# Gate weights copied into their PSUM bank by ScalarE and VectorE instead of two matmuls, and the early order of ScalarE's work

### Which function is being tuned?

```python
# D=128 features, hidden 256, E=8 experts, 1024 tokens, 64 choices (k) a token
h = relu(einsum('edi,bsi->bsed', proj_in, x))
o = einsum('eid,bsed->bsei', proj_out, h)
onehot = one_hot(ensembles, E)
gate = einsum('bks,bkse->bse', weights, onehot)   # sum over k of the weights whose choice is e
x = x + einsum('bsei,bse->bsi', o, gate)
...
```

### What was edited?

The two products with the identity that brought `chl` to PSUM are gone, and the rounding of the identity with them. For the first half of the tokens ScalarE copies rows 0 to 63 straight from the loaded weights, unrounded, and VectorE writes the rest of rows 64 to 127 into the bank. For the second half ScalarE copies all rows of `chl`, after chunk 15. On VectorE the mask of expert 0 goes from ahead of `hl` of chunk 1 to behind it, and the mask of expert 1 from behind chunk 1 to behind chunk 2. On ScalarE the roundings of experts 3 and 4 go one chunk later, and each gate copy goes behind the next chunk's `hh`. The transposes that spread `rstd` go one chunk later on TensorE.

```diff
@@ ScalarE
+            def show_choices(h):
+                if h == 0:
+                    act.wait_ge(cw_in[0], 16)
+                    src, rows = cw, slice(0, P // 2)
+                else:
+                    act.wait_ge(chl_ready, HALVES)
+                    act.wait_ge(mask_ready, E)
+                    src, rows = chl, slice(0, P)
+                nc.scalar.activation(chl_ps[rows, :], half(src, h)[rows, :], ACT.Copy).then_inc(chl_shown, 1)
...
-            act.wait_ge(ident_ready, 1)
-            nc.scalar.activation(ident_r[:, :], ident[:, :], ACT.Copy).then_inc(ident_rounded, 1)
             hi_second_expert(1)
+            show_choices(0)
             for m in range(M):
...
                 hi_hidden(m)
+                if m == CH * E - 1:
+                    show_choices(1)
...
                 if m % CH:
-                    if n >= 1:
-                        gate_copy(n - 1)
                     if E - 1 <= n < E + 2:
                         float_ffn(n + 1 - E)
-                    if n == 0:
-                        hi_expert(3)
+                    if n == 1:
+                        hi_expert(4)
                 else:
-                    if n == 0:
-                        hi_expert(2)
+                    if n >= 2:
+                        gate_copy(n - 2)
+                    if n < 2:
+                        hi_expert(n + 2)
                     elif n + 3 < E:
                         hi_expert(n + 3)
...
+            gate_copy(STEPS - 2)
             gate_copy(STEPS - 1)
@@ VectorE
             def hi_routing(h):
                 dve.wait_ge(cw_in[h], 16)
-                nc.vector.tensor_copy(half(chl, h), half(cw, h)).then_inc(chi_ready, 1)
+                nc.vector.tensor_copy(half(chl, h)[P // 2:P, :], half(cw, h)[P // 2:P, :]).then_inc(chi_ready, 1)
 
             def lo_routing(h):
                 dve.wait_ge(chi_ready, h + 1)
-                low = half(chl, h)[P // 2:P, :]
-                nc.vector.tensor_tensor(low, half(cw, h)[P // 2:P, :], low.bitcast(f32),
-                                        ALU.subtract).then_inc(chl_ready, 1)
+                dve.wait_ge(chl_shown, h + 1)
+                nc.vector.tensor_tensor(chl_ps[P // 2:P, :], half(cw, h)[P // 2:P, :],
+                                        half(chl, h)[P // 2:P, :].bitcast(f32), ALU.subtract).then_inc(chl_ready, 1)
...
                 if m == 0:
                     lo_routing(0)
-                    mask(0)
-                if m % CH:
+                if m in (1, 2):
+                    mask(m - 1)
+                if m % CH and m > 1:
                     if m < M - 1 and m // CH + 1 != MASK_BY_POOL:
                         mask(m // CH + 1)
@@ TensorE
-            def show_choices(h):
-                pe.wait_ge(ident_rounded, 1)
-                pe.wait_ge(chl_ready, h + 1)
-                if h > 0:
-                    pe.wait_ge(mask_ready, E)
-                nc.tensor.matmul(chl_ps[:, :], ident_r[:, :], half(chl, h),
-                                 start=True, stop=True).then_inc(chl_shown, 1)
...
-                if m == 2 * E + 2:
+                if m == 2 * E + 3:
                     spread_rstd()
...
-                if m == CH + 1:
-                    show_choices(0)
-                if m == CH * E + 1:
-                    show_choices(1)
```

More of the change, by code:

```diff
@@ L95, in xattn_ffn_program @@
         ident = sb("ident", [P, P])
-        ident_r = sb("ident_r", [P, P], f32r)
         centre = sb("centre", [P, P])
@@ L169, in xattn_ffn_program @@
         chl_ready = sem("chl_ready")
-        ident_rounded = sem("ident_rounded")
         chl_shown = sem("chl_shown")
@@ L613, in mask @@
                     dve.wait_ge(chl_shown, h + 1)
+                    dve.wait_ge(chl_ready, h + 1)
                 if n >= MR:
```

### What did one profiled run look like?

The page is one execution under the profiler, slowest core; times in us unless marked ns, Lnnn a source line. Parts: engine busy times, 40 slices in busy tenths (PEclk is TensorE's granted clock), DMA queues, the critical chain, the costliest instruction groups (busy, mean ns, idle before and its releaser), DMA issues.

```text
span 76.0 us, 1264 instructions
## 1 busy us (share of the span) xinstructions
PE 70.7 (93%) x365; PEld 59.1 (78%) x365; DVE 59.7 (79%) x136; ACT 50.0 (66%) x110; POOL 51.5 (68%) x58
## 2 busy tenths in 40 slices
PE   3999977999999999989999999999999999999960
PEld 2778536888888888858887888888889998899950
DVE  0107969999999998775589999998799797477780
ACT  1627757955997929573887545699773548899810
POOL 5334989219997549599967664878967568577800
PEclk9999999999999999999999999999999999999999
DMA  0998999940000000000000000000000000000224
GB/s 9 276 331 270 305 337 403 421 163 1 0 0 0 0 0 13 4 0 0 0 0 0 0 0 0 9 0 4 0 0 0 0 0 0 0 9 0 69 69 138
DMA packets 3462, 5.38 MB, mean 71 GB/s; under 512 B 384, under 2 KB 1664, under 8 KB 3456
## 3 DMA queue, kind: packets, MB, share of 16 engines
q1 hardware_dynamic: 3168, 5.05, 19.2%
q10 hardware_dynamic: 288, 0.26, 1.1%
HBM read 4.78 MB, written 0.52 MB: 70 GB/s over the span
## 4 chain that ended last, share of the span: by engine, by line
PE 84%; DVE 6%; issue 3%; POOL 2%; ACT 2%; POOLq 0%; DVEq 0%
PE hid L808 12%; PE hid L812 11%; PE hid L809 11%; PE outp L812 10%; PE outp L808 10%; PE outp L809 10%; PE gate_ps L804 5%; PE outp L737 4%; DVE hl L623 3%; PE tr_ps L764 2%; POOL rstd L341 1%; PE chl_ps L808 1%; PE chl_ps L812 1%; PE tr_ps L746 1%; PE gate_ps L746 1%
## 5 line engine op out<-in xcount | busy, mean ns | idle before, releaser
L623 DVE SCALAR_TENSOR_TENSOR hl<-hid,hh 128x512 fp32r<-128x512 f32 x32 | 21.7, 681 | 3.4 <-ACT hh L471 3.4
L356 POOL TENSOR_TENSOR acc<-acc,gated 128x512 f32<-128x512 f32 (+1 forms) x14 | 17.4, 1241 | 7.4 <-DVE gated L634 7.3
L471 ACT ACTIVATE hh<-hid 128x512 fp32r<-128x512 f32 x32 | 19.0, 597 | 1.5 <-PE hid L812 1.1
L465 ACT ACTIVATE gbc<-gate_ps 128x512 f32<-128x512 f32 x16 | 9.6, 602 | 11.6 <-PE gate_ps L804 11.6
L808 PE MATMUL hid<-nh,weh 128*128 128x512 f32 x30 | 12.3, 411 | 1.0 <-DVE hl L623 1.0
L812 PE MATMUL outp<-hl,weh 128*128 128x512 f32 (+1 forms) x32 | 12.3, 383 | 0.0
L808 PE MATMUL outp<-hh,weh 128*128 128x512 f32 (+1 forms) x32 | 12.3, 383 | 0.0
L809 PE MATMUL outp<-hh,wel 128*128 128x512 f32 (+1 forms) x32 | 12.2, 383 | 0.0
L812 PE MATMUL hid<-nl,weh 128*128 128x512 f32 x30 | 11.7, 390 | 0.0
L809 PE MATMUL hid<-nh,wel 128*128 128x512 f32 x30 | 11.7, 389 | 0.0
L616 DVE SCALAR_TENSOR_TENSOR msk<-ids,chl_ps 128x512 fp32r<-128x512 int32 x15 | 10.2, 678 | 0.7 <-PE chl_ps L790 0.7
(11 more groups left out here) (110 smaller groups left out, 151.4 us busy)
## 6 DMA issues: line engine op xcount, KB each, us to landing
we<-w_experts SPq DMA_DIRECT2D x6, 256.0 KB, 6.8
wf<-w_ffn SPq DMA_DIRECT2D x1, 576.0 KB, 7.5
cw<-ctx_kt SPq DMA_DIRECT2D x2, 256.0 KB, 5.4
ids<-ids_kt SPq DMA_DIRECT2D x2, 256.0 KB, 5.7
xt<-x_tok SPq DMA_DIRECT2D x2, 256.0 KB, 6.7
out_feat<-res SPq DMA_DIRECT2D x4, 128.0 KB, 1.7
we<-w_experts ACTq DMA_DIRECT2D x2, 128.0 KB, 3.0
xf<-x_feat SPq DMA_DIRECT2D x2, 128.0 KB, 2.6
```

Source lines behind the costliest of these rows:

```text
L356: nc.gpsimd.tensor_tensor(a, before, gated[:, n % 2, c], ALU.add).then_inc(acc_done, 1)
L465: nc.scalar.activation(gbc[:, n % 2, :], gate_ps[:, :], ACT.Copy).then_inc(gbc_ready, 1)
L471: nc.scalar.activation(hh[:, m % HR, :], hid[m % HB][:, :], ACT.Relu).then_inc(hh_ready, 1)
L623: nc.vector.scalar_tensor_tensor(out=hl[:, m % HR, :], in0=hid[m % HB][:, :], scalar=0.0, in1=hh[:, m % HR, :].bitcast(f32), op0=ALU.max, ...
```

### How fast was the old version?

| | value |
|---|---|
| time, median of three runs | 77.77 us |
| time of the profiled execution | 77.83 us |
| span of the profiled execution | 76.0 us |
| TensorE busy (matmuls) | 70.7 us, 93% |
| VectorE busy | 59.7 us, 79% |
| GpSimd busy | 51.5 us, 68% |
| ScalarE busy | 50.0 us, 66% |
| granted TensorE clock | 1.0 of full speed |
| TensorE's share of the chain that ended last | 84% |

### What was expected?

The prediction took TensorE to bound the kernel from about 12.7 us to the end of the experts. It summed 0.9 + 0.23 + 0.48 = 1.6 us, from 77.77 to 76.2 us, with a range of 75.8 to 77.0.

### Did it help?

The edit saved 1.6% of the run time.

The changed kernel takes 76.54 us (median of four runs, 76.44 to 76.64) against 77.73 us before (77.64 to 77.87): a ratio of 0.9843 with a 95% interval of 0.9817 to 0.9868, 1.2 us less. The span of the profiled execution went from 76.0 to 74.7 us, its time from 77.83 to 76.59 us. In what follows two executions, one each of two experiments, at 77.95 and 77.98 us, are left out as disturbed: the others of the same kernels lie 1.3 us lower.

What follows compares the result with a forecast made beforehand.

Steps and rivals of the forecast that it cites:

- The front term: At the start, chunk 4's first product begins near 11.0 us instead of 11.89: 0.9 us gained, that product's own slot included.
- ScalarE's copy ahead of the first `hh`: At the start, the copy can delay the first `hh` by some 0.2 us, hidden behind GpSimd's work on expert 2's weights.
- The slot and the gap: Second `chl` product's slot from 32.41 to 33.09 us: 0.23 us gained; idle before the `rstd` transposes at 33.80 closes: 0.48 us.
- what it loses in front it never gets back: From about 12.7 us to the experts' end TensorE starts a matmul every 0.23 us, so time taken from its stream counts.
- GpSimd's bound: The rest of expert 2's weights on GpSimd, 9.13 to 10.87 us, left alone by the change; chunk 4 starts near 11.0.

### Why was the prediction right, and where its sum was too large?

**The main cause is that VectorE no longer waits for TensorE's product in the middle of its queue, and the new order alone is enough for that.** As forecast, the bank that chunk 4 writes was held until `hl` of chunk 1 was made, which stood on VectorE behind a mask that waited 0.72 us for a product. With the order of VectorE and ScalarE alone changed and both products kept, the kernel took 76.73 us against 77.74, 1.0 us less of the 1.2 us that the whole change gave, and chunk 4 started at 10.95 instead of 11.89 us. With both products gone and only the mask of expert 0 put back in front, the kernel took 76.34 us, so nothing was lost that the runs resolve: the mask had nothing left to wait for. So the product's place in TensorE's stream at the start was not the cost, but VectorE's wait for it. Not run was the kernel with the products gone and all of the old order kept.

**The front term** was forecast at 0.9 us and measured 0.86 at the start of chunk 4, ended by GpSimd's `wel` of expert 2 as said (it ran to 10.97 us instead of 10.87). ScalarE's copy ahead of the first `hh` was to delay it by some 0.2 us. `hh` came at 7.77 instead of 7.41 us, but the first products were slow in that execution. In the changed kernel with the mask put first, whose first products were not, it came right behind the copy at 7.46, so the copy itself cost 0.05 us there.

**The slot and the gap**, that is the second product's place in the stream and the idle time ahead of the `rstd` transposes, were forecast at 0.23 and 0.48 us and measured 0.24 (TensorE from 0.74 to 0.98 us ahead) and 0.52 (to 1.50) at the place. Seven matmuls stand in the added chunk, 1.59 us from 32.34 to 33.93, and not six; the gap closes with either. But the two were not worth their 0.71 us. With the order alone TensorE reached chunk 23 at 40.83 us and in the changed kernel at 40.49, 0.34 earlier, and the times are 0.2 us apart. In the changed kernel with the transposes of `rstd` put back the time was 76.47 us, no loss that the runs resolve.

**The step that failed is "what it loses in front it never gets back"**, that is, that TensorE bounds the kernel from 12.7 us to the end of the experts and keeps every gain. The terms add up to 1.6 us, TensorE was 1.50 us ahead at 36 us, and 1.32 arrived at the last expert. The time came out 1.2 us lower instead of 1.6. That step treats TensorE as the only bound. A second chain runs beside TensorE's with almost no slack: VectorE's queue, then GpSimd's gated sums, its mask, and the sum with x, for which TensorE waits at chunk 23. Its rows in the changed kernel, GpSimd from 30 to 40 us, and TensorE's at chunk 23:

```profile
30.45 1.30 POOL L354 TENSOR_TENSOR acc<-acc,gated 128x512 f32<-128x512 f32 x1 [0.34 <-DVE gated L647]
31.70 1.03 POOL L339 TENSOR_TENSOR rstd<-veps,neg_half 128x4 f32<-128x4 f32 x1
32.71 1.51 POOL L323 TENSOR_SCALAR named<-ids 128x512 f32<-128x512 int32 x1
34.30 1.30 POOL L326 TENSOR_TENSOR msk<-chl,named 128x512 fp32r<-128x512 f32 x1
35.56 2.67 POOL L354 TENSOR_TENSOR acc<-acc,gated 128x512 f32<-128x512 f32 x2
39.03 1.31 POOL L358 TENSOR_TENSOR acc<-scaled,xf 128x512 f32<-128x512 f32 x1 [0.81 <-DVE scaled L653]
...
40.06 0.39 PE L817 MATMUL outp<-hl,weh 128*128 128x512 f32 x1
40.49 0.63 PE L795 MATMUL tr_ps<-ident,acc 128*128 128x128 f32 x4
```

From the first of these sums on the trace names no idle time of GpSimd until it hands over to VectorE and takes the sum with x. From the start of the first row to the start of the last it takes 8.58 us, and 8.57 to 8.60 in the traces of all six experiments, whether only the order was changed, the `rstd` transposes were moved, the mask put first, ScalarE's order put back or a subtraction split. Only the kernel before took 9.01, with a wait of 0.52 us for a gated output in it; the order alone removed that wait, and so did the later `rstd` transposes alone. The transposes then start 0.15 us after the sum's end, at 40.49 us, where TensorE could have had them at 40.29 (40.06 + 0.23). In the kernel before they could have been at 41.80 (41.57 + 0.23) and stood at 41.93, so the wait was there already, 0.13 us, under the size at which the list of waits names one.

That this chain takes what TensorE gains is shown best by the changed kernel with GpSimd's subtraction for expert 2 made in two halves: chunk 4 at 10.70 instead of 11.03 us, the transposes at 40.47 instead of 40.49, a span of 74.7 in both. Of the 0.33 us it lost 0.21 by 17 us, where it stood for VectorE's `hl`, and nearly all of the rest in front of the transposes. In the same way the changed kernel with the mask of expert 0 put first was 0.28 us behind at chunk 4 and level at chunk 23. The opposite case is the changed kernel with ScalarE's order put back: in its profiled execution (77.35 us) GpSimd's sums were 0.92 us late, TensorE could have had the transposes at 40.96 us, and they started at 41.41. The two chains run close together, and either can be last: with the order alone changed GpSimd's sum had ended at 40.35 us and TensorE came later.

**What made the second chain itself earlier** is also the order. VectorE's first statistics of the second half's tokens started at 14.05 us before and at 13.46 after, 0.59 earlier, since the 0.72 us of idle time is gone. The second piece came at chunk 14, where the copy of a gate had stood on ScalarE (28.29 us) ahead of the rounding of the normalised tokens (28.78), for which VectorE idled 0.33 us. The rows of the kernel before, ScalarE and VectorE from 26 to 31 us:

```profile
28.29 0.60 ACT L465 ACTIVATE gbc<-gate_ps 128x512 f32<-128x512 f32 x1 [1.44 <-PE gate_ps L804]
28.78 0.59 ACT L449 ACTIVATE nh<-tr_ps 128x512 fp32r<-128x512 f32 x1
...
29.41 0.69 DVE L595 TENSOR_TENSOR nl<-tr_ps,nh 128x512 fp32r<-128x512 f32 x1 [0.33 <-ACT nh L449]
```

With the gate copy behind `hh`, VectorE starts that work at 28.41 without idle time, and GpSimd's sum of the fifth gated output starts at 30.45 instead of 31.47 us: 1.02 earlier. The kernel with the order alone has it at 30.47, so this too needs no removed product. In the profiled execution with ScalarE's order put back, the gate copy stood ahead again and made VectorE 0.15 us later, on top of 0.28 us behind the rounding of expert 3 and at the chunk after it.

The prediction priced only TensorE's stream and missed this part of the order's worth, so that the measured time lies as near to its 76.2 us as it does is in part luck: had GpSimd's fifth sum come only 0.6 us earlier, the transposes of chunk 23 would have started near 40.9 us instead of 40.49 (an estimate: 30.87 + 8.58 + 1.46), and the time near 77.0, the edge of its range.

**What stays open.** After chunk 23 the changed kernel's lead shrinks by another 0.12 us, and from 12 to 29 us by 0.09, in steps of 0.01 to 0.03 us with no wait named: matmuls that start 0.24 us apart instead of 0.23. No run isolates this. What ScalarE's order is worth in the time is open too. With it put back the four runs took 77.35, 77.23, 76.55 and 76.56 us. In the trace of the first, VectorE was 0.91 us late at chunk 14, 0.48 of it by its write into the bank, which took 1.76 us behind an instruction of GpSimd, and 0.43 by waits for ScalarE. The last two runs lost nothing and have no trace.

### What carries over to other kernels?

When one engine is 93% busy, look at the engine that ends its waits: an instruction that waits in the middle of a queue delays everything behind it, and moving the ready work ahead of it may be worth more than removing what it waits for. Before adding up gains on the busiest engine, find the next place where it meets the other chains and subtract its present arrival from theirs: gains above that slack are lost. Short waits are not named in a list (matmuls 0.38 and 0.43 us apart had none named here, and one 0.54 apart a wait of 0.15); compare the start-to-start distance of matmuls with the undisturbed one (0.23 us here) to see them.

### What did the runs show of the hardware that was not expected?

VectorE and GpSimd held each other up where both read two operands in SBUF. VectorE's subtraction over 64 rows took 0.71 us where it issued 0.01 us ahead of GpSimd's, and 1.76 us where it issued 0.09 us behind: GpSimd's ended at 9.74 us and VectorE's at 10.31. When VectorE is first, GpSimd's op pays: in the trace of the changed kernel with the mask put first, the subtraction that issued while VectorE's ran (until 9.74 us) took 1.74 us, and the next, equally large, took 1.30 (timeline, GpSimd, 9 to 12 us):

```profile
9.14 1.74 POOL L306 TENSOR_TENSOR wel<-we,weh 128x512 fp32r<-128x512 f32 x1
11.38 1.30 POOL L306 TENSOR_TENSOR wel<-we,weh 128x512 fp32r<-128x512 f32 x1 [0.51 <-ACT weh L419]
```

The Trainium skill, page "SBUF — State Buffer", section "Who interferes with whom", states that the port pair which the two share is an exclusive lock, so the second op blocks until the first is done. The case with GpSimd first agrees. With VectorE first the sum comes out 0.16 us short: 0.60 us of blocking and 1.30 of work would be 1.90 us, and the op took 1.74. Which of the two issued first wasn't the same in every trace of the changed kernel and its variants. Whether that explains why the four runs with ScalarE's order put back fall into two pairs (76.55 and 77.3) wasn't tested.

The first matmuls of the stream didn't run at the same pace in every execution. In the changed kernel's trace those with 256 columns start about 0.22 us apart from 5.94 to 7.04 us, and 0.12 apart from 7.22 on; in the trace before most are 0.12 apart from 5.94 on. The granted clock in the profile's table of stretches reads 1.00 for both from 5.9 to 7.2 us. The changed kernel's row (us, busy time of PE, PEld, DVE, ACT and POOL with their instructions, granted clock, DMA share, GB/s):

```profile
5.90:7.20 1.30, 1.30 (x8) 1.30 (x7) 0.84 (x4) 1.23 (x4) 0.46 (x1) 1.00 1.01 266
```

The distances differ by a factor of about two, as the levels of 1.2 and 2.4 GHz do, but the granted clock of 1.00 is the upper level in both traces, so the cause stays open. The slow pace made the first `hh` of the changed kernel up to 0.36 us later than before, hidden behind GpSimd's bound, and it is not an effect of the change: the changed kernel with only the `rstd` transposes put back has the same instructions up to there and the faster pace from 6.20 us.
